# Two adding stores per granule instead of one, and the moments of t finished by ScalarE

### What does this kernel compute?

```python
def _L1_conv_ref(x, w_v, w1, gn_gamma, gn_beta, w2, b2):
    t = relu(group_norm(d4_1x1(x, w1), gn_gamma, gn_beta, cmid))
    wgt = einsum('oi,bighw->boghw', w2, t.reshape(b, cmid, 8, h, w)) + b2[None, :, None, None, None]
    wv = ...                                  # the 3x3 taps of each g turned or mirrored
    xv = d4_1x1(x, w_v)
    pats = unfold_patches(xv, k).reshape(b, G, gc, 8, k * k, h, w)
    out = (wv * pats).sum(axis=4)             # nine products per output
    return out.reshape(b, G * gc * 8, h, w)

# layer 0
x = x + _L0_conv_ref(_gn(x), L0_conv_kernel)
# layer 1
x = x + _L1_conv_ref(_gn(x), L1_conv_w_v, L1_conv_w1, L1_conv_gn_gamma, L1_conv_gn_beta, L1_conv_w2, L1_conv_b2)
```

### What does the change do?

`store` becomes two adding stores: `store_own` adds VectorE's and TensorE's sum (`acc`, now a ring of 2) to the output, issued after GpSimd's second add of the granule; `store_sum` adds GpSimd's sum (`sum_p`, a ring of 2), issued after the first add of the next granule, and waits for the same granule's `store_own`. The first of the five products is written straight into `sum_p`, so GpSimd adds four times per granule instead of five. That product waits for the `store_sum` of two granules before. Mean deviation, spread, variance plus epsilon, scale and bias of t are made by ScalarE; the two small matmuls take a bank of TensorE's ring of two, and the power on GpSimd moves from (13, 4) to (14, 1).

```diff
-ACC_RING = 4
+ACC_RING, SUM_RING, COPY_RING = 2, 2, 4
+NADD = NP - 1
+OWN_AT, SUM_AT = 2, 1
...
-RSTD_AT = (13, 4)
+RSTD_AT = (14, 1)
 EDGES = 2
-SETUP = 4
+SETUP = 5
...
                 yield ("values", n + AHEAD), V_BANKS[n + AHEAD]
             if more:
+                if n == MOMENTS_AT:
+                    yield ("means", 0), 1
                 yield from order_of_half(n, BLOCK_T_1, INVERSE_1, BLOCK_V_1, FORWARD_1)
+                if n == MOMENTS_AT:
+                    yield ("variances", 0), 1
                 yield from order_of_half(n, BLOCK_T_2, INVERSE_2, BLOCK_V_2, FORWARD_2)
...
-            u, q4, r = (n // GRANS) % UNITS, n % GRANS, n % ACC_RING
-            if not first(i, n - ACC_RING + 1):
-                wait_apart(sp, sp_apart, stored[r], i * (16 * N_GRAN // ACC_RING) + 16 * (n // ACC_RING))
+            u, q4, r = (n // GRANS) % UNITS, n % GRANS, n % COPY_RING
+            if not first(i, n - COPY_RING + 1):
+                wait_apart(sp, sp_apart, sum_stored[r % SUM_RING],
+                           i * (16 * N_GRAN // SUM_RING) + 16 * ((n - COPY_RING) // SUM_RING + 1))
...
         def means(i):
             pe.wait_ge(t_local, i + 1)
-            if not first(i):
-                pe.wait_ge(*p_done(i, -3, NP - 1))
-            nc.tensor.matmul(ps[:, STAT_BANK, MEAN0:MEAN0 + MT], blk[:], mv[:, :, 0], start=True, stop=True).then_inc(t_mean, 1)
+            b = take()
+            nc.tensor.matmul(ps[:, b, 0:MT], blk[:], mv[:, :, 0], start=True, stop=True).then_inc(mm_full, 1)
 
         def variances(i):
             pe.wait_ge(t_spread, i + 1)
-            nc.tensor.matmul(ps[:, STAT_BANK, VAR0:VAR0 + MT], blk[:], spread, start=True, stop=True)                .then_inc(t_var, 1)
+            b = take()
+            nc.tensor.matmul(ps[:, b, 0:MT], blk[:], spread, start=True, stop=True).then_inc(mm_full, 1)
...
+        def keep_means(i):
+
+            b = take()
+            nc.scalar.activation(minus_mean, ps[:, b, 0:MT], ACT.Copy, scale=-1.0).then_inc(kept, 1)
+            act.wait_ge(kept, chunk_end(i, "means", 0))
+            for m in range(MT):
+                last = nc.scalar.activation(dev[:, m:m + 1], mv[:, m, 0:1], ACT.Identity, bias=minus_mean[:, m:m + 1])
+            last.then_inc(t_moments, 1)
+            act.wait_ge(t_moments, 3 * i + 1)
+            for m in range(MT):
+                last = nc.scalar.activation(spread[:, m:m + 1], dev[:, m:m + 1], ACT.Identity,
+                                            bias=mv[:, m, 1:2], scale=dev[:, m:m + 1])
+            last.then_inc(t_spread, 1)
+
+        def keep_variances(i):
+
+            b = take()
+            nc.scalar.activation(var_eps, ps[:, b, 0:MT], ACT.Identity, bias=eps).then_inc(kept, 1)
+
+        def t_affine(i):
+
+            act.wait_ge(t_rstd, i + 1)
+            for m in range(MT):
+                last = nc.scalar.activation(t_scale[:, m:m + 1], rstd[:, m:m + 1], ACT.Identity, scale=gam[:, m:m + 1])
+            last.then_inc(t_moments, 1)
+            act.wait_ge(t_moments, 3 * i + 2)
+            for m in range(MT):
+                last = nc.scalar.activation(t_bias[:, m:m + 1], minus_mean[:, m:m + 1], ACT.Identity,
+                                            bias=bet[:, m:m + 1], scale=t_scale[:, m:m + 1])
+            last.then_inc(t_moments, 1)
+            act.wait_ge(t_moments, 3 * i + 3)
...
         def relu(i, u):
-            act.wait_ge(t_norm, i + 1)
+            if u == 0:
+                t_affine(i)
...
+                    if n == MOMENTS_AT:
+                        keep_means(i + 1)
...
+                        keep_variances(i + 1)
                         keep_values(i + 1, 0)
...
         def t_rstd_of(i):
-            pool.wait_ge(t_var_eps, i + 1)
+            pool.wait_ge(kept, chunk_end(i, "variances", 0))
             nc.gpsimd.tensor_tensor(rstd, var_eps, power[:], ALU.pow).then_inc(t_rstd, 1)
 
         t_rstd_of(0)
 
-        def store(i, n):
-            r = n % ACC_RING
-            pool.wait_ge(p_added, i * (NP * N_GRAN) + NP * (n + 1))
-            pool.wait_ge(resid_in[r], i * (64 * N_GRAN // ACC_RING) + 64 * (n // ACC_RING + 1))
-            nc.gpsimd.dma_start(out[i, n], acc[:, r, :], accum_op=ALU.add).then_inc(stored[r], 16)
+        def store_own(i, n):
+
+            r, c = n % ACC_RING, n % COPY_RING
+            pool.wait_ge(own, i * (OWN * N_GRAN) + OWN * (n + 1))
+            wait_apart(pool, pool_apart, copied[c], i * (64 * N_GRAN // COPY_RING) + 64 * (n // COPY_RING + 1))
+            nc.gpsimd.dma_start(out[i, n], acc[:, r, :], accum_op=ALU.add).then_inc(own_stored[r], 16)
+
+        def store_sum(i, n):
+
+            img, at = (i, n) if n >= 0 else (i - 1, n + N_GRAN)
+            r = at % SUM_RING
+            pool.wait_ge(p_added, i * (NADD * N_GRAN) + NADD * (n + 1))
+            wait_apart(pool, pool_apart, own_stored[at % ACC_RING], i * (16 * N_GRAN // ACC_RING) + 16 * (n // ACC_RING + 1))
+            nc.gpsimd.dma_start(out[img, at], sum_p[:, r, :], accum_op=ALU.add).then_inc(sum_stored[r], 16)
 
         def period(i, more=True):
             for n in range(N_GRAN):
-                r = n % ACC_RING
-                pool.wait_ge(own, i * (OWN * N_GRAN) + OWN * (n + 1))
-                for j in range(NP):
-                    k = NP * n + j
-                    pool.wait_ge(p_ready, i * (NP * N_GRAN) + k + 1)
+                total = sum_p[:, n % SUM_RING, :]
+                for j in range(1, NP):
+                    k = NADD * n + j - 1
+                    pool.wait_ge(p_ready, i * (NP * N_GRAN) + NP * n + j + 1)
                     if not first(i, k):
-                        pool.wait_ge(p_added, i * (NP * N_GRAN) + k)
-                    nc.gpsimd.tensor_tensor(acc[:, r, :], acc[:, r, :], prod_p[:, k % P_RING, :], ALU.add).then_inc(p_added, 1)
+                        pool.wait_ge(p_added, i * (NADD * N_GRAN) + k)
+                    nc.gpsimd.tensor_tensor(total, total, prod_p[:, k % P_RING, :], ALU.add).then_inc(p_added, 1)
+                    if j == SUM_AT and not first(i, n):
+                        store_sum(i, n - 1)
+                    if j == OWN_AT:
+                        store_own(i, n)
                     if more and (n, j) == RSTD_AT:
                         t_rstd_of(i + 1)
-                store(i, n)
 
         period(0)
         with pool.Fori(1, B - 1) as i:
             period(i)
         period(B - 1, more=False)
+        store_sum(B - 1, N_GRAN - 1)
...
-        def t_spreads(i):
-            dve.wait_ge(t_local, i + 1)
-            dve.wait_ge(t_mean, i + 1)
-            nc.vector.tensor_tensor(dev, mv[:, :, 0], ps[:, STAT_BANK, MEAN0:MEAN0 + MT], ALU.subtract).then_inc(t_chain, 1)
-            dve.wait_ge(t_chain, i * CH + UNITS + 1)
-            nc.vector.tensor_tensor(dev, dev, dev, ALU.mult).then_inc(t_chain, 1)
-            dve.wait_ge(t_chain, i * CH + UNITS + 2)
-            nc.vector.tensor_tensor(spread, dev, mv[:, :, 1], ALU.add).then_inc(t_spread, 1)
-
-        def t_add_eps(i):
-            dve.wait_ge(t_var, i + 1)
-            nc.vector.tensor_scalar(var_eps, ps[:, STAT_BANK, VAR0:VAR0 + MT], EPS, None, ALU.add)\
-                .then_inc(t_var_eps, 1)
-
-        def t_affine(i):
-            dve.wait_ge(t_rstd, i + 1)
-            nc.vector.tensor_tensor(t_scale, rstd, gam[:], ALU.mult).then_inc(t_chain, 1)
-            dve.wait_ge(t_chain, i * CH + UNITS + 3)
-            nc.vector.tensor_tensor(dev, t_scale, ps[:, STAT_BANK, MEAN0:MEAN0 + MT], ALU.mult).then_inc(t_chain, 1)
-            dve.wait_ge(t_chain, i * CH + UNITS + 4)
-            nc.vector.tensor_tensor(t_bias, bet[:], dev, ALU.subtract).then_inc(t_norm, 1)
...
         def pooled(i, n, j):
 
-            k = NP * n + j
             if j in (0, 2, 4):
                 tap_wait(i, n, banks_of(P_TAPS[j]))
-            if not first(i, k - P_RING + 1):
-                dve.wait_ge(p_added, i * (NP * N_GRAN) + k - P_RING + 1)
-            product(n, P_TAPS[j], prod_p[:, k % P_RING, :], n % GRANS * QM, QM).then_inc(p_ready, 1)
+            if j == 0:
+                dst = sum_p[:, n % SUM_RING, :]
+                if not first(i, n - SUM_RING + 1):
+                    dve.wait_ge(sum_stored[n % SUM_RING], i * (16 * N_GRAN // SUM_RING) + 16 * (n // SUM_RING))
+            else:
+                k = NADD * n + j - 1
+                dst = prod_p[:, k % P_RING, :]
+                if not first(i, k - P_RING + 1):
+                    dve.wait_ge(p_added, i * (NADD * N_GRAN) + k - P_RING + 1)
+            product(n, P_TAPS[j], dst, n % GRANS * QM, QM).then_inc(p_ready, 1)
...
-                dve.wait_ge(stored[r], i * (16 * N_GRAN // ACC_RING) + 16 * (n // ACC_RING))
+                dve.wait_ge(own_stored[r], i * (16 * N_GRAN // ACC_RING) + 16 * (n // ACC_RING))
...
-            if more and n == N_GRAN - 1:
-                t_affine(i + 1)
-            if more and n == MOMENTS_AT:
-                t_spreads(i + 1)
             pooled(i, n, 0)
```

(52 more changed lines are left out.)

### What does the profiler show before the change?

The page is one execution under the profiler, slowest core; times in us unless marked ns, Lnnn a source line. Parts: engine busy times, 40 slices in busy tenths (PEclk is TensorE's granted clock), DMA queues, the critical chain, the costliest instruction groups (busy, mean ns, idle before and its releaser), DMA issues.

```text
span 5065.8 us, 115951 instructions
## 1 busy us (share of the span) xinstructions
PE 4251.4 (84%) x38012; PEld 1455.9 (29%) x38012; DVE 4474.8 (88%) x7761; ACT 2860.6 (56%) x4642; POOL 4133.2 (82%) x2208
## 2 busy tenths in 40 slices
PE   8999999978988788888878787878787878788864
PEld 3333333322322222222222222222222222222221
DVE  6777777753999999999999999999999999999998
ACT  7999999966545444444545454545454544445421
POOL 6888888842989888888888888889898988798898
PEclk9999999989999999999999999999899999899976
DMA  8999999953545454444444454445454545444433
GB/s 237 256 258 256 258 256 258 256 133 88 126 94 117 93 117 101 105 103 104 113 97 113 97 122 93 113 103 116 94 125 93 116 92 116 97 113 101 96 75 65
DMA packets 872958, 679.47 MB, mean 134 GB/s; under 512 B 560224, under 2 KB 822752, under 8 KB 856032
## 3 DMA queue, kind: packets, MB, share of 16 engines
q1 hardware_dynamic: 835552, 538.55, 37.5%
q0 software_dynamic: 36864, 134.23, 17.2%
HBM read 404.21 MB, written 402.65 MB: 159 GB/s over the span
## 4 chain that ended last, share of the span: by engine, by line
POOL 44%; issue 13%; DVE 11%; PE 8%; POOLq 1%; ACT 1%; DVEq 0%; DMA 0%; SPq 0%; ACTq 0%
POOL acc L1046 43%; DVE prod_d L1098 3%; DVE prod_p L1098 2%; PE ps L783 2%; PE ps L770 2%; DVE ps L1142 2%; PE ps L793 1%; PE ps L742 1%; DVE ps L1098 1%; PE ps L732 1%; DVE six_t L1063 1%; DVE acc L1146 1%; POOL out L1035 1%; DVE x_bias L1090 1%; POOLq L1043 0%
## 5 line engine op out<-in xcount | busy, mean ns | idle before, releaser
L1046 POOL TENSOR_TENSOR acc<-acc,prod_p 128x1024 f32<-128x1024 f32 x1280 | 3093.1, 2417 | 302.9 <-DVE acc L1146 155.9
L1098 DVE TENSOR_TENSOR prod_p<-ps,val 128x1024 f32<-128x1024 f32 x1280 | 1558.6, 1218 | 128.8 <-POOL acc L1046 121.1
L793 PE MATMUL ps<-prod_d,base 128*128 128x512 f32 x1024 | 633.5, 703 | 583.8 <-DVE prod_d L1098 572.7
L1098 DVE TENSOR_TENSOR prod_d<-ps,val 128x512 f32<-128x512 f32 x1536 | 1041.5, 681 | 2.4 <-ACT ps L947 2.4
L300 PE MATMUL ps<-xn,band 64*64 64x512 f32 x8192 | 948.2, 598 | 21.5 <-issue 13.0
L742 PE MATMUL ps<-xh,wh 128*32 128x512 f32 x6144 | 765.8, 630 | 33.3 <-ACT t L906 21.9
L332 POOL TENSOR_TENSOR x_out<-x_out,x_in 128x512 f32<-128x512 f32 x512 | 636.4, 1275 | 0.0
L260 ACT ACTIVATE x_out<-ps 64x512 f32<-64x512 f32 x1024 | 606.3, 592 | 50.6 <-PE ps L300 29.2
L941 ACT ACTIVATE val<-ps 128x512 f32<-128x512 f32 (+1 forms) x640 | 356.3, 557 | 461.4 <-PE ps L770 453.8
L783 PE MATMUL ps<-t,w 128*32 128x256 f32 x9216 | 574.4, 401 | 40.2 <-DVE prod_d L1098 35.1
L770 PE MATMUL ps<-xm,base 128*32 128x256 f32 (+1 forms) x8192 | 589.3, 425 | 15.9 <-ACT xm L921 15.7
(11 more groups left out here) (75 smaller groups left out, 3393.6 us busy)
## 6 DMA issues: line engine op xcount, KB each, us to landing
x_in<-x SPq DMA_DIRECT2D x128, 1024.0 KB, 7.4
x<-x_out SPq DMA_DIRECT2D x256, 512.0 KB, 5.1
xr<-x SPq DMA_DIRECT2D x512, 256.0 KB, 3.5
out<-x SPq DMA_DIRECT2D x1024, 128.0 KB, 2.7
out<-acc POOLq DMA_DIRECT2D x256, 512.0 KB, 5.6
prod_p<-wsrc SPq DMA_DIRECT2D x1, 384.0 KB, 4.6
w<-w2t SPq DMA_DIRECT2D x1, 288.0 KB, 4.4
shift_m<-shifts SPq DMA_DIRECT2D x1, 256.0 KB, 5.6
```

The costliest lines, as they stand in the source:

```text
L793: nc.tensor.matmul(ps[:, D_BANK, :], same, prod_d[:, 0, :], start=False, stop=True, skip_group_check=True)\
L1046: nc.gpsimd.tensor_tensor(acc[:, r, :], acc[:, r, :], prod_p[:, k % P_RING, :], ALU.add).then_inc(p_added, 1)
L1098: return nc.vector.tensor_tensor(dst.rearrange("p (m r w) -> p m r w", m=count, w=W), taps_of(tap).rearrange("p (m r w) -> p m r w", m=1, ...
```

### How fast was the old version?

| what | value |
|---|---|
| median of 3 runs | 5064.24 us (5059.03 to 5066.26) |
| profiled execution, time and span | 5067.52 us, span 5065.8 us |
| busy, share of the span | PE 84%, DVE 88%, ACT 56%, POOL 82% |
| from 3000 to 3241 us (241 us) | PE 198.60, DVE 227.76, ACT 115.49, POOL 205.01 us busy; clock 0.94, DMA share 0.47 |
| chain that ended last, by engine | POOL 44%, issue 13%, DVE 11%, PE 8% |
| L1098 DVE product for GpSimd, 128x1024 | x1280, 1218 ns each |
| L1098 DVE product in halves, 128x512 | x1536, 681 ns each |
| L1142, L1146 DVE sums of halves | x512 each, 691 and 692 ns |
| queue of the adding stores (software) | 134.23 MB, 17.2% of 16 engines' span |

### Did it help?

Change in run time: -3.2%.

The changed kernel takes 4898.77 us (median of 4, 4897.73 to 4904.59) against 5063.1 us before: the ratio is 0.9678, 95% interval 0.9661 to 0.9695. The forecast was 4,885 us.

The account below looks back on a forecast made before the run. GpSimd and VectorE were taken to bind together, VectorE alone after the change. At most 14.5 us per image, less about 2 and 1.5, left 11; 16 x 11 = 176 us gave 4,888, taken as 4,885 us, range 4,810 to 4,975.

Parts of the forecast that it names:

- GpSimd comes off the chain: Second stage: GpSimd, binding together with VectorE before, then needs 12.7 us per granule against VectorE's roughly 14; VectorE alone binds.
- The forecast's 12.7 us per granule: GpSimd's work per granule after the change: four adds of 2.42 us and two store issues of 1.5 us.
- VectorE regains 8.0 us of waiting: VectorE's waits for GpSimd's adds, 8.0 us per image before the change, were to be gained.
- The small operations cost 5.8 us and under 1 us more: VectorE loses its moment operations: three large ones 5.8 us per image, the others under 1 us.
- The variance through ScalarE's queue gives back about 2 us: The variance chain moves to ScalarE's queue; GpSimd's delay there can hold VectorE, losing about 2 us per image.
- The landing of the stores leaves a thin margin, about 1.5 us: Loop from GpSimd's first product through its store's landing: 12.3 us against 14 per granule, losing about 1.5 us per image.
- The threatened landing of 9 us: Slower case: doubled stores land in about 9 us, loop 15.7 us per granule, kernel near 5,240 us; slower given 0.10.
- Sixteen images: Second stage: the forecast multiplied its gain of 11 us per image by 16, making 176 us.
- 14.5 less 3.5: Per image: at most 14.5 us gained by VectorE, less about 2 for the variance and 1.5 for the landing loop.

### Why was the prediction right?

The forecast was 4,885 us with a range of 4,810 to 4,975; the kernel took 4898.77 us against 5063.1. The main cause has two halves. GpSimd makes four adds of 2.4 to 2.5 us per granule instead of five, for one more store issue of about a microsecond: a quiet granule that GpSimd had filled for 14.04 us now goes in 13.19 us at VectorE's pace, and GpSimd waits 1.85 us of it. And VectorE no longer runs 6.6 us of small operations per image. With the four adds and two stores but the moments left to VectorE the kernel took 4968.44 us, and its quiet granules 13.2 us; with only the moments moved to ScalarE it took 4974.8 us, and its quiet granules the old 14.05 us. GpSimd's power was moved in both; that alone gave 5043.8 us, 1.4 us per image. Beyond it the stores gain 5.2 and the moments 5.0 us per image, and the whole change 11.3.

- **GpSimd comes off the chain: right.** Its adds were 56.5% of the chain before and are not among the leading parts after; it waits 48 us per image for products. With the fifth add given back and the two stores kept, the time returned to 5031.67 us and a quiet granule to 14.02 us, so the separation of the sums by itself does not hold the gain. That run also lengthens by an add the loop through the landing of GpSimd's store, so how much of its loss is GpSimd's load is not shown. The forecast's 12.7 us per granule of GpSimd's work were too many: it is 13.19 - 1.85 = 11.34 us, since behind another add an issue holds GpSimd up by 0.6 us and not by 1.5.
- **VectorE regains 8.0 us of waiting: right in kind, too large.** Its waits for GpSimd went from 8.3 to 2.0 us per image, 6.3 us. Beyond that, idle time ahead of a product for which the trace shows no wait grew from 4.0 to 9.6 us in twelve images; with it the term was 5.8 us.
- **The small operations cost 5.8 us and under 1 us more: right as to their time.** They are 79.1 / 12 = 6.6 us. Taking them away gained less: with the moments alone moved to ScalarE the image was 6.4 us shorter, of which the move of the power gives 1.4 and the rest 5.0. Beside the new stores the same operations took 4.4 us, and taking them away there gained 4.7 us.
- **The variance through ScalarE's queue gives back about 2 us: wrong.** GpSimd waited for it 0.0 us in twelve steady images, against 7.5 us in each image before: ScalarE wrote the variance before GpSimd had ended the add ahead of the power. The wait went by the power's later place, (14, 1) for (13, 4): with only that moved, and VectorE still making the variance, it was gone as well. ScalarE does stand still for the new chain, 92.2 / 12 = 7.7 us per image ahead of the mean, but GpSimd does not wait for it.
- **The landing of the stores leaves a thin margin, about 1.5 us: right, slightly large.** They landed in 5.5 and 5.9 us (5.6 before), and VectorE waited 11.4 / 12 = 1.0 us per image. The wait comes from the loop and not from the doubled stores: without the store of VectorE's sums it was still 10.5 us in twelve images. What the second store costs lies elsewhere: without it the image was 1.9 us shorter, and VectorE waited 28.1 us for TensorE in twelve images in place of 39.5. The threatened landing of 9 us as the usual case did not come.
- **Left out of the sum:** VectorE's waits for TensorE rose from 28.2 to 39.5 us in twelve images, 0.9 us per image.
- **Sixteen images: one too many.** The first power stands at 1436 us in both kernels and the spans differ by 15 times 11.3 us. The forecast multiplied by 16, which makes 11 of the 14 us that it lies below the measured time.

In sum 14.5 less 3.5 was forecast and 11.3 came. The regained waits were 2.2 us too large, the new wait for TensorE cost 0.9 us, and the variance, expected to cost 2 us, cost nothing. These terms make 5.8 + 6.6 - 1.0 - 0.9 = 10.5 us and leave 0.8 us without a place. That VectorE would bind once GpSimd had four adds was foreseen; that the sum came out so close is in part luck, since the errors cancel.

### What carries over to other kernels?

Where two engines bind in turn, ask which granules each of them binds: here GpSimd bound the quiet granules at 14.04 us. The four adds and two stores shortened them to 13.2 us, and taking the small operations from VectorE left them as they were and gained elsewhere. Before the gains of two partial runs are added up, see whether both contain the same step: here both had the moved power, and its 1.4 us per image had to be counted once. And the time of an operation isn't what taking it away gains: the small operations took 6.8 us per image with the power moved, and their removal gained 5.0. An adding DMA can take over an add of a loaded engine, as long as the loop that the buffers close through its issue and landing stays shorter than the other engine's granule: here that cost 1.0 us of waiting per image, and 7.0 us with one add more in the loop.

### What was not expected of the hardware?

- A VectorE operation on 128 x 2 elements took up to 2.34 us, and three of them had medians of 1.76 to 2.26 us. The same operations took 160 ns in the first image, before GpSimd had begun its adds, and those with an operand in PSUM took 145 to 159 ns throughout. An add of GpSimd is about 2.4 us long. The Trainium skill, "SBUF — State Buffer", section "SBUF: two separate sides", says that a VectorE operation with two SBUF inputs and a GpSimd operation that reads SBUF exclude each other for the whole instruction, and the one that starts second waits. By that rule the trace agrees: only the operations with both inputs in SBUF are long, up to 2.34 us. No run here tried the rule by itself.
- One more adding store of 512 KB per granule raised the DMA share from 0.46 to 0.71, and the landing only from 5.6 to 5.9 us for one store and to 5.5 us for the other. The plain transfers on the other queue slowed more in proportion: the copies of 128 KB from 2.7 to 3.2 us and the loads of 256 KB from 3.5 to 4.0 us, and back to 2.7 and 3.3 us without the store of VectorE's sums. The issue that follows an add took 1.17 us for `acc` and 0.87 us for `sum_p`; why they differ wasn't tried.
- A wait of 7.5 us per image on GpSimd was worth 1.4 us when it was taken away by itself, since 1.7 us of GpSimd's standing still went and the rest turned into waiting for VectorE's sum.
